# Two signed depthwise convolutions: 19 buffers, a lead of 8 to 12 pairs, and the first bands moved to ScalarE's queue

### Which function is being tuned?

```python
def conv(x, kernel):                     # depthwise 3x3, SAME, 256 channels
    xq, kq = ste_sign(x), ste_sign(kernel)          # +1 or -1
    return conv_general_dilated(xq, kq.reshape(3, 3, 1, C), (1, 1), 'SAME', feature_group_count=C)

def _gn(v, G=32, eps=1e-5):              # groups of 8 channels, mean over H, W and the group
    ...
    return (v - m) / sqrt(s + eps)

x = x + conv(_gn(x), L0_conv_kernel)     # x: (16, 112, 112, 256) float32
x = x + conv(_gn(x), L1_conv_kernel)
```

### Which lines change?

The pair buffers grow from 15 to 19. The loads of pairs 0 to 7 are issued at once; after that the lead grows from 8 pairs ahead to 12, over the first seven pairs. The rows of group 0 are stored in two pieces from ScalarE's queue, and all of group 0's bands and edge sums are issued from that queue, none from SyncE's. VectorE sums image 0 too, and the counts of filler matmuls ahead of the first convolutions change.

```diff
--- before.py
+++ after.py
@@ -52,8 +52,8 @@
 PAIR = 2
 PAIRS = ITEMS // PAIR
 GROUP_PAIRS = N // PAIR
-BUFFERS = 15
-FETCHED = 8
+BUFFERS = 19
+FETCHED, DEEPER = 8, 4
 SLOTS = 2
 SLOT_PITCH = 256
 MEAN1_AT = PAIR * W
@@ -65,14 +65,16 @@
 PARTS = tuple(range(c, c + BANK_CHANNELS) for c in range(0, GROUP, BANK_CHANNELS))
 PLACE_AHEAD, STORE_ROWS_AHEAD = 5, 4
 FIRST_LOAD_BANDS_PAIR = 2
-WARM_UP = (26, 6, 5)
+WARM_UP = (22, 8, 6)
 LAST_WARM_UP = 4
 WARM_W = 512
 RING = 2
 SUMS = 8
 CONSTANTS = 11
 FIRST_ONES = 5
-DVE_SUMMED = (1, 3, 5)
+DVE_SUMMED = (0, 1, 3, 5)
+FIRST_ROWS_W = M + 1 + FIRST_BANDS
+ROWS_PAIR = 5
 EDGE_SUMS, NEXT_SUMS = 3, 4
 FIRST_FILLS = 4
 AVERAGERS = 2
@@ -132,6 +134,7 @@
         taps_signed = sem("taps_signed")
         tap_sums_ready = sem("tap_sums_ready")
         sum_rows_ready = sem("sum_rows_ready")
+        first_rows_stored = sem("first_rows_stored")
         rows_stored = sem("rows_stored")
         layer1_loaded = sem("layer1_loaded")
         bands_loaded = [sem(f"bands_loaded{g}") for g in range(GROUPS)]
@@ -226,6 +229,15 @@
                                         row_taps[:, g, :, :, dy, :].rearrange("r c l d -> r l c d"),
                                         -4.0, None, ALU.mult, saturate=False).then_inc(taps_placed, 1)
 
+        def rows_done(g):
+
+            return (g + 1) * DMA
+
+        def store_first_rows(queue):
+            queue.wait_ge(taps_placed, TAPS)
+            for first, end, signal in ((0, FIRST_ROWS_W, first_rows_stored), (FIRST_ROWS_W, ROW_W, rows_stored)):
+                queue.dma_start(band_rows[:, 0, first:end], rows[:, first:end].bitcast(BYTE)).then_inc(signal, DMA)
+
         def store_rows(queue, g):
             queue.wait_ge(taps_placed, TAPS * (g + 1))
             queue.dma_start(band_rows[:, g, :], rows[:, :].bitcast(BYTE)).then_inc(rows_stored, DMA)
@@ -266,23 +278,15 @@
                          bass.AP(k.tensor, 0, [[0, COPIES], [1, CC * LAYERS * TAPS * TAPS]])
                          ).then_inc(row_taps_loaded, DMA)
             load(0)
-            sp.wait_ge(constants_set, GAPS)
-            sp.wait_ge(rows_stored, DMA)
-            load_bands(sp, 0, 0, FIRST_BANDS, bands_loaded[0], range(0, H // 2, COPIES))
-            sp.wait_ge(first_sums_set, NEXT_SUMS)
-            sp.wait_ge(first_sums0_filled, 1)
-            load_first_sums(sp, 0, FIRST_BANDS, bands_loaded[0])
-            load(1)
-            load(2)
-            load_bands(sp, 0, FIRST_BANDS, REGION - 1, layer1_loaded)
-            sp.wait_ge(first_sums_set, NEXT_SUMS + 1)
-            load_first_sums(sp, FIRST_BANDS, GROUP_BANDS, layer1_loaded)
-            for p in range(3, FETCHED):
+            for p in range(1, FETCHED):
                 load(p)
-            store_rows(sp, 1)
+                if p == ROWS_PAIR:
+                    store_rows(sp, 1)
+            fetched = FETCHED
             for p in range(PAIRS):
-                if p + FETCHED < PAIRS:
-                    load(p + FETCHED)
+                while fetched <= min(p + FETCHED + min((p + 1) // 2, DEEPER), PAIRS - 1):
+                    load(fetched)
+                    fetched += 1
                 for piece in range(pieces(p)):
                     size = GROUP // pieces(p)
                     sp.wait_ge(added, len(PARTS) * p + len(PARTS) // pieces(p) * (piece + 1))
@@ -291,7 +295,7 @@
                     if g >= BAND_RING and p == store_rows_pair(g):
                         store_rows(sp, g)
                     if p == load_bands_pair(g):
-                        sp.wait_ge(rows_stored, DMA * (g + 1))
+                        sp.wait_ge(rows_stored, rows_done(g))
                         if g >= BAND_RING:
 
                             sp.wait_ge(conv1_ready, len(PARTS) * GROUP_PAIRS * (g - 1))
@@ -413,15 +417,22 @@
                 act.dma_start(taps[layer * CC:(layer + 1) * CC, :, :], k[:, layer, :, :]).then_inc(taps_loaded, DMA)
             act.wait_ge(idle_set, 1)
             nc.scalar.activation(probe[:, :], idle[:, 0:1], ACT.Sign)
-            store_rows(act, 0)
+            store_first_rows(act)
 
             act.wait_ge(first_tap_sums_ready, 3)
             nc.scalar.activation(first_sums[:, 0, :, :, 1:H - 1],
                                  first_tap_sums[:, 2, :, 0, :].unsqueeze(3).broadcast_to([1, GROUP, TAPS, H - 2]),
                                  ACT.Copy, scale=2.0, saturate=False).then_inc(first_sums0_filled, 1)
             act.wait_ge(constants_set, GAPS)
-            act.wait_ge(rows_stored, DMA)
-            load_bands(act, 0, 0, FIRST_BANDS, bands_loaded[0], range(H // 2, H, COPIES))
+            act.wait_ge(first_sums_set, NEXT_SUMS)
+            act.wait_ge(first_sums0_filled, 1)
+            load_first_sums(act, 0, FIRST_BANDS, bands_loaded[0])
+            act.wait_ge(first_rows_stored, DMA)
+            load_bands(act, 0, 0, FIRST_BANDS, bands_loaded[0])
+            act.wait_ge(rows_stored, rows_done(0))
+            load_bands(act, 0, FIRST_BANDS, REGION - 1, layer1_loaded)
+            act.wait_ge(first_sums_set, NEXT_SUMS + 1)
+            load_first_sums(act, FIRST_BANDS, GROUP_BANDS, layer1_loaded)
             for i in range(SLOTS * PAIR):
                 if i not in DVE_SUMMED:
                     sum_image(i)
@@ -490,6 +501,7 @@
                 nc.vector.tensor_scalar(sign_of(0, i, slice(0, GROUP)), item(i), own_mean0(i), 1.0,
                                         ALU.is_ge, ALU.subtract).then_inc(first_sign0_ready, 1)
 
+            sum_image(0)
             sum_image(1)
             dve.wait_ge(constants_set, FIRST_ONES)
             sign0(0)
@@ -516,7 +528,8 @@
             nc.vector.tensor_scalar(row_taps[:, 1:, :, :, :, :], row_taps[:, 1:, :, :, :, :], 0.0, 0.5, ALU.is_ge, ALU.subtract
                                     ).then_inc(row_taps_signed, 1)
             dve.wait_ge(row_taps_signed, 2)
-            dve.wait_ge(rows_stored, DMA)
+            dve.wait_ge(first_rows_stored, DMA)
+            dve.wait_ge(rows_stored, rows_done(0))
             place_taps(1)
             sum_image(3)
             sign0(2)
@@ -557,7 +570,7 @@
                     add(p, part)
                 for g in range(BAND_RING, GROUPS):
                     if p == place_pair(g):
-                        dve.wait_ge(rows_stored, DMA * g)
+                        dve.wait_ge(rows_stored, rows_done(g - 1))
                         place_taps(g)
 
         @block.tensor
```

### What did one profiled run look like?

The page is one execution under the profiler, slowest core; times in us unless marked ns, Lnnn a source line. Parts: engine busy times, 40 slices in busy tenths (PEclk is TensorE's granted clock), DMA queues, the critical chain, the costliest instruction groups (busy, mean ns, idle before and its releaser), DMA issues.

```text
span 197.1 us, 5410 instructions; the slowest of 8 cores (188.2 to 197.1 us)
## 1 busy us (share of the span) xinstructions
PE 175.8 (89%) x1649; PEld 155.3 (79%) x1649; DVE 166.5 (84%) x324; ACT 150.8 (76%) x287; POOL 98.2 (50%) x138
## 2 busy tenths in 40 slices
PE   6984988999999999999889999999849999999950
PEld 2362777999989999999778887898739999999940
DVE  6764578899999999999958888998917999999890
ACT  3605489999998999997878889987396999985400
POOL 3700245666666666666545554566335666666000
PEclk9997699999999999999999999999987999999997
DMA  4559999999999999999999999999999998555545
GB/s 93 172 166 254 253 239 242 268 329 327 319 308 334 326 342 325 308 270 346 335 342 306 340 315 324 301 305 330 350 332 324 303 356 303 205 185 166 171 125 198
DMA packets 9998, 54.88 MB, mean 278 GB/s; under 512 B 1651, under 2 KB 2102, under 8 KB 9970
## 3 DMA queue, kind: packets, MB, share of 16 engines
q1 hardware_dynamic: 9748, 54.22, 88.0%
q10 hardware_dynamic: 222, 0.31, 0.5%
HBM read 28.19 MB, written 26.31 MB: 277 GB/s over the span
## 4 chain that ended last, share of the span: by engine, by line
DMA 38%; PE 25%; DVE 16%; issue 8%; SPq 5%; ACT 4%; DVEq 1%; POOL 1%; ACTq 0%; POOLq 0%
PE slots L624 22%; DMA pairs<-x 14%; DMA band_rows<-rows 14%; DVE pairs L546 8%; DMA bands<-sum_rows 8%; DVE signs L537 7%; ACT unread L373 2%; SPq L238 2%; SPq L248 2%; PE slots L598 1%; ACT unread L385 1%; PE slots L569 1%; DMA row_taps<-k 1%; DVEq L92 1%; ACT compared L410 0%
## 5 line engine op out<-in xcount | busy, mean ns | idle before, releaser
L624 PE MATMUL slots<-signs,bands 113*128 113x224 bf16 x1536 | 159.9, 262 | 6.2 <-POOL signs L324 3.3
L624 PEld LDWEIGHTS slots<-signs,bands 113*128 113x128 fp8e4 x1536 | 145.4, 100 | 16.9 <-issue 9.1
L537 DVE SCALAR_TENSOR_TENSOR signs<-slots,pairs 112x448 bf16<-112x448 f32 x128 | 79.3, 683 | 0.8 <-PE slots L598 0.7
L546 DVE TENSOR_TENSOR pairs<-pairs,slots 112x448 f32<-112x448 f32 x128 | 73.0, 617 | 1.3 <-PE slots L624 1.3
L373 ACT ACTIVATE unread<-pairs 112x896 bf16<-112x896 f32 x61 | 57.3, 944 | 19.4 <-DMA pairs<-x 17.7
L385 ACT ACTIVATE unread<-slots 112x896 bf16<-112x896 f32 x62 | 56.1, 908 | 6.0 <-PE slots L624 4.9
L351 POOL TENSOR_SCALAR steep<-pairs,means 112x896 bf16<-112x896 f32 x30 | 30.4, 1014 | 38.6 <-DVE means L529 38.6
L410 ACT ACTIVATE compared<-pairs,means 112x896 bf16<-112x896 f32 x30 | 31.0, 1032 | 4.5 <-DVE means L529 4.5
L324 POOL TENSOR_SCALAR signs<-compared 112x896 bf16<-112x896 bf16 x30 | 28.6, 953 | 5.9 <-ACT compared L410 5.7
L324 POOL TENSOR_SCALAR signs<-steep 112x896 bf16<-112x896 bf16 x30 | 28.5, 949 | 4.9 <-POOL steep L351 4.2
L341 POOL TENSOR_TENSOR pair_sums<-pair_sums,conv_sums 112x2 f32<-112x2 f32 x31 | 6.1, 197 | 30.6 <-ACT unread L385 30.6
(11 more groups left out here) (35 smaller groups left out, 20.4 us busy)
## 6 DMA issues: line engine op xcount, KB each, us to landing
pairs<-x SPq DMA_DIRECT2D x32, 784.0 KB, 22.3
out<-pairs SPq DMA_DIRECT2D x30, 784.0 KB, 20.3
bands<-band_rows SPq DMA_DIRECT2D x12, 148.7 KB
out<-pairs SPq DMA_DIRECT2D x2, 392.0 KB, 2.9
out<-pairs SPq DMA_DIRECT2D x4, 196.0 KB, 3.1
band_rows<-rows SPq DMA_DIRECT2D x3, 152.2 KB
bands<-band_rows SPq DMA_DIRECT2D x4, 74.2 KB
band_rows<-rows ACTq DMA_DIRECT2D x1, 152.2 KB
```

Of the source, the lines that this page charges most:

```text
L537: nc.vector.scalar_tensor_tensor(sign_of(1, i, channels), slot_of(i)[:, channels, :], minus_mean1(i), item(i)[:, channels, :], ALU.subtrac ...
L546: nc.vector.tensor_tensor(where, where, taken, ALU.subtract).then_inc(added, 1)
L624: last = nc.tensor.matmul(slots[:, p % SLOTS, c, 0:PAIR * W], bands[:, g % BAND_RING, at:at + M], signs[layer][:, p % RING, c, :, dx:dx + ...
```

### How fast was the old version?

| | |
|---|---|
| three runs | 195.9, 197.23, 197.33 us; median 197.23 |
| profiled execution, its own time | 198.62 us |
| its span on the slowest core (2) | 197.1 us |
| spans of the other cores | 188.2 to 192.7 us |
| granted TensorE clock by core | 0.965 to 0.992 |
| busy on core 2 | PE 175.8 us (89%), DVE 166.5 (84%), ACT 150.8 (76%), POOL 98.2 (50%) |
| moved by core 2 | 54.88 MB, mean 278 GB/s |
| one x load, issue to landing | 22.3 us (median of 32) |
| one store of a pair | 20.3 us (median of 30) |

### Faster or slower?

New time over old: 1.044, so slower.

| | before | after |
|---|---|---|
| median of the runs, us | 197.28 (195.9 to 200.27, 4 runs) | 206.8 (203.7 to 207.54, 4 runs) |
| ratio after / before | | 1.044, 95% interval 1.029 to 1.058 |
| spans of the cores in the profiled execution, us | 188.2 to 197.1 | 196.0 to 204.8 |
| first convolution of a core starts at, us | 11.2 to 13.1 | 24.5 to 26.2 |
| last convolution matmul of a core starts at, us | 181.3 to 190.6 | 189.4 to 198.6 |

The kernel became slower, by a ratio of 1.044.

A forecast was written before the change was run, and what follows sets the result against it. It took DMA bytes (4.9 us a pair) and TensorE as nearly equal limits, with later idling from late x loads. 197.2 - 5.2 (x waits) - 1.5 (start) + 4 (bands) = 194.5 us, 190.5 to 199 in 8 of 10 cases.

The forecast's parts named there:

- The start: At the kernel's start, x load 1 issued at once lands some 5 us earlier; shared DMA engines and ScalarE leave 1.5 us gain.
- The x waits: From 80 to 145 us TensorE idles as x loads come late; a lead of 12 pairs removes most of 5.2 us.
- The band round trip: Four more queued loads lengthen the row store to about 33 us; bands of groups 2 and 3 land late, costing 4 us.
- The chain of before: In SyncE's ordered queue a band-row store takes 24.50 us, SyncE stands behind it, and the next x load is issued late.
- The rival named for the slower side: Band round trip costs about 7 us in group 3, 3 in group 2, start gains nothing: 202 us; slower by over 1%, 0.20.

### Why was the prediction wrong?

The forecast was 194.5 us, faster, with 199 us as its upper end; the kernel took 206.8 us against 197.28 by the medians, and the ratio, 1.044 (1.029 to 1.058), stands for 8.6 us. The main cause is the late start. The x loads of pairs 0 to 5 are queued at once and three more soon after, and the rows and bands of group 0 share the DMA engines with them: the first row store takes 8 to 9 us where it took 3 to 4.6, the band loads behind it take another 10.6 to 12.5 us, and the first convolution starts at 24.5 to 26.2 us instead of 11.2 to 13.1. The second cause is the longer lead, which delays the band reloads of the later groups. With the new start alone the kernel was slower by 3.6 us (ratio 1.023, 1.015 to 1.030), with the longer lead alone by 2.7 (1.016, 1.008 to 1.025); the two intervals overlap, so that the start weighs more is likely and not shown.

- **The start, priced at a gain of 1.5 us, is the step that failed.** The prediction named the sharing of the DMA engines and the issues on ScalarE, but held them to 3.5 us beside the 5 us that load 1 would land earlier. The first convolution came some 13.6 us later (medians of the cores, 11.97 to 25.54 us). It needs pair 0 and the bands; x load 1 was never its wait. With the x loads held back behind the first bands, and nothing else changed, it began at 12.0 to 13.6 us, and the band loads ended 2.0 to 3.1 us after the last issue that it needs; with four x loads let through first, it began at 17.6 to 21.1. What was missing was a sum over bytes: 5.02 MB of SyncE's queue, more than six loads, had moved on core 4 before the first convolution, and the small band transfers got 0.38 of the 3.18 MB moved between 12 and 25 us. The Trainium skill ("Trainium Kernel Development and Optimization", Key Constraints) says that DMAs of SyncE and ScalarE run on the same 16 DMA engines and interleave; by that rule another queue is no protection from the x loads, and the trace agrees (the row store went from 3.07 us to 8.07 us for its first half alone on core 4).
- **What the late start costs in the end is less than it is late.** With the new start alone the kernel took 200.4 us against 196.8, 3.6 us for some 13 us of delay: during the delay several pairs are loaded, and the 9.5 to 17.7 us that ScalarE stood for x loads before are gone. The longer lead takes away the same waits, and they can be gained only once: with a long lead and without the wait for reloaded bands, the new start costs 10.7 us (201.43 against 190.68 us).
- **The x waits, priced at 5.2 us, went nearly as said.** With 19 buffers and the longer lead, and the wait for reloaded bands taken away, TensorE idled 0.15 us between 60 and 160 us and the kernel took 190.68 us against 196.21, a ratio of 0.974 (0.965 to 0.984): 5.5 us, of which the 0 to 1.3 us that the kernel before itself waited for reloaded bands may be a part.
- **The band round trip, priced at 4 us, was the right mechanism, sized too small.** With the longer lead alone TensorE waited 4.6 to 8.5 us for bands on all eight cores, and the wait together with the slow clock behind it cost 199.52 against 190.68 us, 8.8 us over two comparisons (8.4 by their ratios to the kernel before, 1.016 and 0.974). It hit group 1 too, which the prediction left out. The row store of group 3 itself took 26.2 to 29.2 us where it had taken 21.3 to 24.5, and not 33 (the prediction's own terms, 24.5 and 9.7, add up to 34). The chain of before was also misread: its 24.50 us are from issue to landing, and SyncE stood for only 2.6 us of them; with the longer lead its longest stand was 7.0 to 9.0 us.
- **Together.** In parts of the time before: the lead without band waits 0.974, with the late start 1.028, and with the real bands 1.044. These steps lead to the measured time because each ratio starts where the last one ends; they are no check of it. The last step, the band waits in the whole change, is about 3 us (TensorE waited 0 to 4.5 us per core) and is not clear of noise: the intervals 1.021 to 1.036 and 1.029 to 1.058 overlap.
- **The rival named for the slower side** was the band round trip with no gain at the start, 202 us. It had half of the cause. A start that is slower than before was not among the cases, and so the range ended too low.

Whether the band waits would vanish with the real bands (by a third slot, or with the rows on a queue without x loads) was not tried.

### What carries over to other kernels?

Before loads are issued earlier, add up the bytes that are then queued beside the small transfers that the first work waits for, at the rate of that stretch: between one and four first x loads let through, each put the first convolution off by about 1.8 us ((18.5 - 13) us over three loads), though it was in another queue. A deeper prefetch is paid for by every round trip that shares its queue, so compare the trip with the time until its result is used: here a row store is issued about ten pairs of 4.9 us before its bands are used, and with the longer lead alone the trip through DRAM took 50.4 us (core 0, 95.90 to 146.28 us), with a wait of 4.1 us at its end. And a DMA in the chain of waits is shown from issue to landing; the view of who waited for whom says how much of it anybody stood for.

### What did the runs show of the hardware?

- Loads without stores of pairs beside them kept the DMA engines at a share of 1.02 to 1.03 with 251 to 253 GB/s in the changed kernel and 271 GB/s in the one before (12 to 20 us; all on core 4, the other cores of the one before with a share of 0.98 or more 222 to 277); with loads and stores mixed, a share of 1.01 moved 316 to 331 GB/s in 80 to 140 us of the changed kernel, and 370 GB/s in 150 to 160 us of the changed kernel (core 4). A bound from bytes needs the rate of its own mix.
- Two queues share unevenly by bytes: 226 packets and 0.38 MB of ScalarE's queue went beside 451 packets and 2.80 MB of SyncE's. The Trainium skill ("DMA: Bandwidth & Descriptors", Queues, rings and completion order) has each DMA engine go round the queues that have work, packet by packet. By that rule neither queue starves and the one with the smaller packets gets fewer bytes, and the trace agrees as to both (1.7 KB a packet against 6.2). The counts of packets were 1 to 2 and not equal; whether the profile counts the packets of that rule is not shown.
- TensorE's granted clock was 0.50, the level of 1.2 GHz, in 20 to 30 us after it had stood still for 12.5 us, and its first 24 matmuls took 4.64 us where they had taken 2.48 with the bands in time. A wait for bands can be followed by a slow stretch: behind the wait of 4.1 us at group 3, with the longer lead alone, 48 matmuls took 6.38 us at a granted clock of 0.73, and 4.74 us behind one of 1.7 us in the changed kernel (core 4).
